# Attention and scores on opposite halves of TensorE's rows, with V made quad by quad

**Trace summary.** How to read it: one execution, slowest core, us unless ns; L and a number is a source line. 1 busy time by engine, 2 the same in 40 slices (tenths; PEclk the granted TensorE clock), 3 DMA queues, 4 the chain that set the end, 5 groups by cost and what they waited for, 6 DMA issues and landing times.

```text
span 1007.0 us, 35421 instructions
## 1 busy us (share of the span) xinstructions
PE 986.9 (98%) x11030; PEld 843.4 (84%) x11030; DVE 732.6 (73%) x3149; ACT 876.7 (87%) x3049; POOL 624.1 (62%) x909
## 2 busy tenths in 40 slices
PE   5899999999999999999999999999999999999998
PEld 4688888888888888888888888888888888888886
DVE  4777777777777777767777777877777777777764
ACT  4889889889888989888998898998888888899895
POOL 1666566656666656666666666665666565666563
PEclk9999999999999999999999999999999999999999
DMA  4000000000000000000000000000000000000000
GB/s 136 7 8 12 12 8 8 8 11 11 9 8 6 11 11 12 6 11 6 11 11 11 7 11 6 11 11 12 6 9 8 11 11 11 7 6 11 7 7 12
DMA packets 23505, 12.49 MB, mean 12 GB/s; under 512 B 4592, under 2 KB 22768, under 8 KB 23408
## 3 DMA queue, kind: packets, MB, share of 16 engines
q1 hardware_dynamic: 23408, 11.55, 4.8%
HBM read 7.35 MB, written 4.19 MB: 11 GB/s over the span
## 4 chain that ended last, share of the span: by engine, by line
PE 96%; ACT 1%; DMA 1%; DVE 1%; issue 1%; SPq 1%; DVEq 0%; ACTq 0%
PE ps_o L367 19%; PE ps_s L335 16%; PE ps_s L322 16%; PE ps_w L385 9%; PE ps_t L281 8%; PE ps_t L283 6%; PE ps_t L282 6%; PE ps_x L281 4%; PE ps_x L283 4%; PE ps_x L282 4%; PE ps_w L421 2%; PE ps_x L411 1%; PE ps_w L393 1%; DMA bv_b<-in_bv 1%; PE ps_x L429 1%
## 5 line engine op out<-in xcount | busy, mean ns | idle before, releaser
L798 POOL TENSOR_TENSOR p_sb<-p_sb,inv 128x256 f32<-128x256 f32 (+1 forms) x512 | 413.6, 829 | 295.3 <-DVE inv L527 295.3
L691 ACT ACTIVATE p_sb<-p_sb,low 128x128 f32<-128x128 f32 (+1 forms) x1024 | 457.2, 453 | 66.7 <-DVE low L536 66.2
L536 DVE CUSTOM_DVE_ANT_0 p_sb<-ps_s,mask 128x128 f32<-128x128 f32 (+1 forms) x1024 | 301.9, 351 | 131.8 <-PE ps_s L322 126.8
L691 ACT ACTIVATION_READ_ACCUMULATOR p_sb<-p_sb,low 128x1 f32 x1024 | 201.2, 196 | 0.0
L367 PE MATMUL ps_o<-pt_sb,v_sb 128*64 128x256 f32 (+1 forms) x2048 | 194.7, 332 | 0.2 <-DVE pt_sb L522 0.2
L367 PEld LDWEIGHTS ps_o<-pt_sb,v_sb 128*64 128x64 f32 x2048 | 126.8, 136 | 75.4 <-issue 37.9
L335 PE MATMUL ps_s<-ident,p_sb 128*128 128x128 f32 x1536 | 188.9, 273 | 0.2 <-DVE low L536 0.2
L322 PE MATMUL ps_s<-qk 64*64 64x128 f32 (+3 forms) x4096 | 171.7, 304 | 1.1 <-ACT qk L703 1.0
L335 PEld LDWEIGHTS ps_s<-ident,p_sb 128*128 128x128 f32 x1536 | 170.8, 140 | 0.9 <-issue 0.7
L281 PE MATMUL ps_t<-xt_hi,wqk_hi 128*128 128x256 f32 x512 | 158.7, 310 | 5.3 <-ACT qk L703 5.3
L283 PE MATMUL ps_t<-xt_hi,wqk_lo 128*128 128x256 f32 x512 | 144.9, 283 | 0.0
(11 more groups left out here) (85 smaller groups left out, 1383.4 us busy)
## 6 DMA issues: line engine op xcount, KB each, us to landing
xin<-in_x SPq DMA_DIRECT2D x64, 64.0 KB, 2.3
out<-res SPq DMA_DIRECT2D x64, 64.0 KB, 2.1
wqt<-in_wq_t SPq DMA_DIRECT2D x2, 256.0 KB, 3.3
wkt<-in_wk_t SPq DMA_DIRECT2D x2, 256.0 KB, 4.6
wv_f<-in_wv SPq DMA_DIRECT2D x1, 512.0 KB, 6.7
bv_b<-in_bv SPq DMA_DIRECT2D x1, 512.0 KB, 8.2
wo_f<-in_wo SPq DMA_DIRECT2D x1, 512.0 KB, 4.0
lvt<-in_leaf_values_t SPq DMA_DIRECT2D x1, 128.0 KB, 2.8
```

What stands on the lines that cost most here:

```text
L536: last = V.tensor_tensor_reduce(p_sb[p % PBUF][:, h, lo:hi], ps_s[p % 2][h][:, lo:hi], mask[:, lo:hi], 1.0, MASKED, ALU.add, ALU.min, low[ ...
L691: last = A.activation(p_sb[p % PBUF][:, h, lo:hi], p_sb[p % PBUF][:, h, lo:hi], ACT.Exp, bias=low[p % LBUF][:, h, t:t + 1], scale=-1.0, ac ...
L798: last = G.tensor_tensor(s[:, :, lo:hi], s[:, :, lo:hi], r[:, :, t:t + 1].to_broadcast([P, 2, hi - lo]), ALU.mult)
```

**Starting point.**

| what | value |
| --- | --- |
| median of 3 runs | 1008.89 us (1006.43 to 1009.08) |
| profiled execution: time, span | 1008.84 us, 1007.0 us |
| PE (TensorE matmul) busy | 986.9 us, 98% |
| PEld (weight loads, beside PE) busy | 843.4 us, 84% |
| ACT (ScalarE) busy | 876.7 us, 87% |
| DVE (VectorE) busy | 732.6 us, 73% |
| POOL (GpSimd) busy | 624.1 us, 62% |
| chain of waits that ended last | PE 96%, ACT 1%, DMA 1%, DVE 1%, issue 1% |
| scores (L322) in that chain | 16% |
| attention (L367) in that chain | 19% |
| scores (L322): matmul instructions | 4096, mean 304 ns |
| attention (L367): matmul instructions | 2048, mean 332 ns |
| transposed probabilities (L335) | 1536, mean 273 ns |
| mean granted TensorE clock | 0.996 |

**Computes.**

```python
x = L0_attn_residual                              # (32, 256, 128)
xn = _layernorm(x, axis=-1)
# attention, 16 heads of 64
Q = jnp.einsum('hmd,bsm->bshd', W_Q, xn) + b_Q
K = jnp.einsum('hmd,bsm->bshd', W_K, xn) + b_K
V = jnp.einsum('hmd,bsm->bshd', W_V, xn) + b_V
QK = jnp.einsum('bqhd,bkhd->bhqk', Q, K)
QK_masked = jnp.where(causal, -jnp.inf, QK)       # a query sees no later key
soft = jax.nn.softmax(QK_masked / math.sqrt(D_HEAD), axis=-1)
attn = jnp.einsum('bhqk,bkhd->bqhd', soft, V)
attention = jnp.einsum('em,bqe->bqm', W_O, attn.reshape(b, q, 1024)) + b_O
# tree of depth 8: 255 gates, 256 leaves
gate = sigmoid((xn @ Wq.T) @ routers.T)
leaf_prob = product of gate or 1 - gate along each path
tree = (leaf_prob @ leaf_values) @ Wout_w.T + Wout_b
out = x + attention + tree
```

**Change tried.** Attention is cut by halves of the keys' partitions. While rows 64 to 127 make the scores of the second head of both pairs, rows 0 to 63 attend with the keys on their partitions; then TensorE waits until those sums are done and they change over, the scores of pair 0 standing ahead of that wait. Both kinds of product are issued interleaved. The attention products take only those queries that see a block of 64 keys. V is made for a quad (256 columns, both tiles in one bank) instead of for one tile and 512 columns. V and the transposed xn have one buffer each instead of two, the products of the tree in bank ps_x and their neighbours on ScalarE and VectorE are reordered, and the V weights are rounded and split in the first slots instead of before them. VectorE masks and ScalarE exponentiates by head instead of by pair. TensorE's loop has one row as its body, those of the other engines two as before.

```diff
-    VH = 512
-    VQ = QT * E // VH
     WP = 512 // P
     QUADS = PAIRS // 2
+    VH = E // QUADS
     SLOTS = BATCH * QUADS
-    LOOP = 2 * QUADS
-    FIRST, START = -1, 2 * QUADS
-    TURNS = (SLOTS - START) // LOOP - 1
-    END = START + TURNS * LOOP
-    PLOOP = 2 * LOOP
+    FIRST, FIRST_ROW = -1, 2
...
-        xt_hi = [sb(f"xt_hi{i}", [DM, SEQ], f32r) for i in range(2)]
-        xt_lo = [sb(f"xt_lo{i}", [DM, SEQ], f32r) for i in range(2)]
-        v_sb = [sb(f"v_sb{i}", [P, QT, E]) for i in range(2)]
+        xt_hi = sb("xt_hi", [DM, SEQ], f32r)
+        xt_lo = sb("xt_lo", [DM, SEQ], f32r)
+        v_sb = sb("v_sb", [P, QT, E])
...
-        def run(eng, slot):
-            for q in range(FIRST, START):
+        def run(eng, slot, rows):
+            turns = (BATCH - FIRST_ROW - 1) // rows
+            for q in range(FIRST, FIRST_ROW * QUADS):
                 slot(q, None)
-            with eng.Fori(0, TURNS) as turn:
-                for q in range(START, START + LOOP):
-                    slot(q, turn)
-            for q in range(END, LAST + 1):
+            with eng.Fori(0, turns) as turn:
+                for q in range(FIRST_ROW * QUADS, (FIRST_ROW + rows) * QUADS):
+                    slot(q, (turn, rows))
+            for q in range((FIRST_ROW + turns * rows) * QUADS, LAST + 1):
                 slot(q, None)
...
-            def scores(p, turn):
-                i = p % 2
-                wait(pe, qk_kept, p + 1, turn, PLOOP)
-                if p == 1:
+            def await_scores(q, turn):
+                if q == 0:
                     pe.wait_ge(wqk_split, 4)
                 for h in range(2):
-                    wait(pe, pt_kept[h], p - 2 * (T_LAG + 1) + 1, turn, PLOOP)
+                    wait(pe, pt_kept[h], 2 * (q - T_LAG), turn, PAIRS)
+                    if q <= T_LAG:
+                        wait(pe, low_made[h], 2 * q, turn, PAIRS)
+                wait(pe, qk_kept, 2 * q + 2, turn, PAIRS)
                 pe.sem_inc(scores_begun, 1)
-                for products in FIRST_TILE, SECOND_TILE:
-                    for c, queries, keys, at in products:
-                        for h in range(2):
-                            d = slice(h * DH, (h + 1) * DH)
-                            last = nc.tensor.matmul(ps_s[i][h][c * HALF:(c + 1) * HALF, at + keys[0]:at + keys[1]],
-                                                    qk[i][d, 0, queries * HALF:(queries + 1) * HALF],
-                                                    qk[i][d, 1, keys[0]:keys[1]], start=True, stop=True)
-                            if products is SECOND_TILE:
-                                last.then_inc(s_done, 1)
+            def scores(p, h, products):
+                i = p % 2
+                d = slice(h * DH, (h + 1) * DH)
+                for c, queries, keys, at in products:
+                    last = nc.tensor.matmul(ps_s[i][h][c * HALF:(c + 1) * HALF, at + keys[0]:at + keys[1]],
+                                            qk[i][d, 0, queries * HALF:(queries + 1) * HALF],
+                                            qk[i][d, 1, keys[0]:keys[1]], start=True, stop=True)
+                    if products is SECOND_TILE:
+                        last.then_inc(s_done[h], 1)
...
-            def attend(q, turn):
-                b, n = q // QUADS, 2 * (q % QUADS)
-                if n == 0:
-                    wait(pe, v_kept, VQ * (b + 1), turn, 2 * VQ)
-                if q == 0:
-                    pe.wait_ge(lw_kept, 1)
+            SEEN_BY = (((0, 0, HALF), (0, P, 2 * P), (1, P, 2 * P)), ((0, 0, 2 * P), (1, 3 * HALF, 2 * P)))
+            def await_attending(q, turn):
+                b = q // QUADS
+                wait(pe, v_kept, min(q + 1, SLOTS), turn, QUADS)
                 for h in range(2):
-                    wait(pe, pt_kept[h], 2 * q + 2, turn, PLOOP)
-                wait(pe, at_split, q, turn, LOOP)
-                for j in range(2):
-                    for k, (lo, hi, c) in enumerate(((0, 2 * P, 0), (2 * P, 3 * P, P))):
-                        for h in range(2):
-                            col = (2 * (n + j) + h) * DH
-                            last = nc.tensor.matmul(ps_o[h * DH:(h + 1) * DH, j * SEQ + c:(j + 1) * SEQ],
-                                                    v_sb[b % 2][:, k, col:col + DH],
-                                                    pt_sb[(2 * q + j) % TBUF][:, h, lo:hi],
-                                                    start=(j == 0 and k == 0), stop=(k == 1),
-                                                    skip_group_check=True)
-                last.then_inc(pv_done, 1)
+                    wait(pe, pt_kept[h], 2 * q + 2, turn, PAIRS)
+                wait(pe, at_split, q, turn, QUADS)
+                pe.sem_inc(attending_begun, 1)
+            def change_over(q, turn):
+                wait(pe, half_attended, 2 * (q + 1), turn, 2 * QUADS)
+                pe.sem_inc(attending_begun, 1)
+            def attend(q, j, r, i):
+                n = 2 * (q % QUADS)
+                k, lo, hi = SEEN_BY[r][i]
+                keys = slice(r * HALF, (r + 1) * HALF)
+                for h in range(2):
+                    col = (2 * (n + j) + h) * DH
+                    last = nc.tensor.matmul(ps_o[h * DH:(h + 1) * DH, j * SEQ + lo:j * SEQ + hi],
+                                            v_sb[keys, k, col:col + DH],
+                                            pt_sb[(2 * q + j) % TBUF][keys, h, k * P + lo:k * P + hi],
+                                            start=(j == 0 and r == 0 and i == 0),
+                                            stop=(r == 1 and i == len(SEEN_BY[r]) - 1), skip_group_check=True)
+                    if j == 1 and i == len(SEEN_BY[r]) - 1:
+                        last.then_inc(pv_done if r else half_attended, 1)
+            def quarters(q, turn):
+                o = q - V_LAG
+                if is_quad(q):
+                    await_scores(q, turn)
+                if is_quad(o):
+                    await_attending(o, turn)
+                for p in range(2):
+                    if is_quad(q):
+                        scores(2 * q + p, 1, FIRST_TILE)
+                    if is_quad(o):
+                        attend(o, p, 0, 0)
+                        attend(o, p, 0, 1)
+                    if is_quad(q):
+                        scores(2 * q + p, 1, SECOND_TILE)
+                    if is_quad(o):
+                        attend(o, p, 0, 2)
+                if is_quad(q):
+                    scores(2 * q, 0, FIRST_TILE)
+                    scores(2 * q, 0, SECOND_TILE)
+                if is_quad(o):
+                    change_over(o, turn)
+                    attend(o, 0, 1, 0)
+                    attend(o, 0, 1, 1)
+                if is_quad(q):
+                    scores(2 * q + 1, 0, FIRST_TILE)
+                if is_quad(o):
+                    attend(o, 1, 1, 0)
+                if is_quad(q):
+                    scores(2 * q + 1, 0, SECOND_TILE)
+                if is_quad(o):
+                    attend(o, 1, 1, 1)
...
-            def values(b, j, turn):
-                if j == 0:
-                    wait(pe, xt_split, b + 1, turn, 2)
+            def values(b, n, turn):
+                if n == 0:
+                    wait(pe, xt_split, b + 1, turn, 1)
+                elif n == 1:
+                    wait(pe, leaft_split, b, turn, 1)
+                    if b == 0:
+                        pe.wait_ge(v_kept, 1)
+                elif n == 2:
+                    wait(pe, tanh_made, b + 1, turn, 1)
                 else:
-                    wait(pe, v_kept, VQ * b + j, turn, 2 * VQ)
-                if j == 2:
-                    wait(pe, leaft_split, b, turn, 2)
-                if j == 3:
-                    wait(pe, tanh_made, b + 1, turn, 2)
-                t, c = j // (E // VH), j % (E // VH)
-                r = slice(t * P, (t + 1) * P)
-                if b == 0 and j == 0:
+                    wait(pe, v_kept, QUADS * b + n, turn, QUADS)
+                if b == 0 and n == 0:
                     pe.wait_ge(wv_split, 1)
-                split_product(ps_x[:], xt_hi[b % 2][:, r], xt_lo[b % 2][:, r], wv_hi[:, c * VH:(c + 1) * VH],
-                              wv_lo[:, c * VH:(c + 1) * VH]).then_inc(v_done, 1)
+                c = slice(n * VH, (n + 1) * VH)
+                for t in range(QT):
+                    r = slice(t * P, (t + 1) * P)
+                    last = split_product(ps_x[:, t * VH:(t + 1) * VH], xt_hi[:, r], xt_lo[:, r], wv_hi[:, c],
+                                         wv_lo[:, c])
+                last.then_inc(v_done, 1)
             def slot(q, turn):
                 b, n = q // QUADS, q % QUADS
-                if is_quad(q):
-                    scores(2 * q, turn)
-                    scores(2 * q + 1, turn)
-                if is_quad(q - V_LAG):
-                    attend(q - V_LAG, turn)
+                quarters(q, turn)
```

(161 more changed lines are left out.)

123 lines of the change are left out of this document (61 added, 62 removed).

**Forecast.** The prediction took TensorE, 98% busy, to bound the kernel. Its terms, -18 (products) + 9 (change-over) + 1 (V by quads) - 1.5 (V weights) = -9.5 us from 1008.89, gave 999 us, 8 in 10 between 973 and 1033 us.

**Effect.** The edit cost 10.2% of the run time.

| | before | after |
| --- | --- | --- |
| median | 1008.44 us (1006.43 to 1009.08, 4 runs) | 1109.86 us (1109.24 to 1112.94, 4 runs) |
| profiled span | 1007.0 us | 1108.4 us |
| PE busy | 986.9 us | 1030.5 us |
| ACT busy | 876.7 us | 868.1 us |

The kernel became slower by 10.16%: ratio 1.1016, 95% interval 1.0989 to 1.1042.

A forecast was written before the change was run, and what follows sets the result against it.

The forecast's parts named there:

- the first one: Whole kernel: TensorE, busy for 98% of the span, bounds it, so the change counts only as far as it shortens TensorE's stretches.
- Fewer columns, more instructions, 18 us saved: Scores and attention: 1280 columns instead of 1408, 72 instructions instead of 48, 2.57 us instead of 2.71 a quad, 18 us saved.
- The price of 29 ns for an instruction: Scores and attention: each instruction costs 29 ns beyond its columns, so 18 a tile cost 0.52 us.
- The change-over, 0.07 us a quad: Rows 64 to 127 idle until the first half's sums land: 0.05 to 0.3 us a quad, likeliest 0.07, 9 us lost.
- The rival: Scores and attention: 72 instructions at 39 ns each take 2.81 us, kernel about 1030 us; chance of slower by over 0.3%: 0.40.
- V by quads, 1 us: V's products: as many columns as before, but the bank turns over within a slot through ScalarE and VectorE, 1 us lost.
- V's weights taken off the start, 1.5 us: Kernel start: removes most of the 1.92 us that TensorE waits for ScalarE at 16.63 us, 1.5 us saved.

**Why the prediction was wrong.**

The prediction was 999 us (973 to 1033), faster with a chance of 0.50. The changed kernel took 1109.86 us, 101 us more than before.

The step that failed is the first one, that TensorE bounds the kernel and so only its own stretches count; the sum had no term for the waits that the change joined. TensorE was 98% busy in the kernel before, but a ring (a chain of work through another engine that has to close once a slot) was hidden right under it: from a slot's start, over scores, mask, exponentials and the copy of the next quad's Q and K. In the kernel before, that copy for the second pair ended at 512.82 us, with the next slot at 512.94 and the second pair's scores, the first work that needed it, another 0.6 us later. The change made a slot's first product wait for both pairs, and the ring set the pace.

**The main cause is this joint wait at the slot's start, in front of scores and attention alike.** With only the wait for the second pair's Q and K moved in front of that pair's scores, the changed kernel took 1049.23 us: 60.6 us of the 101.7 gone (1109.86 less the 1008.14 that the kernel before took beside the variants). Where the wait holds TensorE, a slot is the ring plus a hand-over, the time from ScalarE's end to TensorE's first product:

- In the slot at 504.63 us the ring is 7.60 us (to ScalarE's end at 512.23). ScalarE stands idle for 1.31 us of it until masked scores come, and for 0.37 us until attention ends. In the kernel before, ScalarE still had exponentials of the slot before to do in that time, and the roundings of the tree's leaves and gates stood at the slot's head. Now the roundings are in the ring: the two slots of a row that hold them last 8.5 to 8.6 us, the other two 8.03 and 8.2 us. What they add was read from these lengths, not tried apart.
- The hand-over is 0.43 us, more than half of it because satisfied waits of attention stood behind the one that came last. With only the order of the two groups turned, so that the waits of the scores came last, the changed kernel took 1080.66 us, 29.2 us less, and the hand-over 0.20 us. This is a part of the 60.6 us, not an addition. The Trainium skill ("Perfetto Trace Analysis", Per-engine timelines, Sequencer-only Instruction) says that the profiler shows only the execution of such an instruction and neither its wait nor the propagation of its semaphore. The trace agrees: in the chain the hand-over appears as a piece "issue" of 0.42 us at 512.24. All such pieces together are 1% of the chain before and 18% after; the hand-overs are somewhat more than a quarter of these 200 us, and the rest are pieces of 0.35 us and less elsewhere, many of them in front of ScalarE's steps.

The wait in itself is not expensive. Put into the kernel before, it cost 13.1 us (1021.22 us), since most slots of TensorE were longer than the ring there. So the 60.6 us belong to the wait together with the new order of the work, and which part of that order made it dear wasn't tried apart.

The other terms of the sum:

- *Fewer columns, more instructions, 18 us saved.* Right in kind. Of the 2.83 us that scores and attention take in a slot, 0.42 us are the change-over, and the products take 1.17 + 1.24 = 2.41 us, 0.30 us less than the 2.71 us before. These hold 64 of the 72 instructions, as eight stood in the 0.42 us; with the change-over's wait put ahead of those eight, all 72 took 2.85 - 0.42 = 2.43 us. The price of 29 ns for an instruction beyond 1.60 ns a column was too high: (2.43 - 2.05) / 18 is 21 ns. The rival, that each of the 72 instructions takes at least 39 ns, so 2.81 us, is refuted.
- *The change-over, 0.07 us a quad.* The second failed step: it is 0.42 us, 54 us over 128 quads, outside the 0.05 to 0.3 us that the prediction allowed, and eats all of the 0.30 us (38 us). The guess came from how long one matmul is drawn in the profile (0.28 us), and leaves out the signal from the sums back to TensorE's sequencer, which came 0.39 us after the last issue, and the wait's own step. With the wait placed ahead of the scores meant to cover it, the kernel took 1050.64 us against 1049.23: the scores had covered nothing, since what is done in that time on one half of the rows leaves the other half with its whole share still to do. The sum of both terms is +0.12 us a quad, 15 us, where the prediction had -9. With the halves of the rows undone, and the pairs waited for one by one, the kernel took 1026.36 us: 22.9 us less than with the moved wait. Beside the 15 us, three quads that attend alone after the last scores cost about 3.8 us by halves, which the prediction left out, and about 2.5 us are a stretch of lower granted clock (0.57) in the profiled execution with the moved wait, which isn't shown to be a cost of the halves.
- *V by quads, 1 us.* Too low. 18.2 us remain in V by quads, the single buffers, the new orders and the one-row loop (1026.36 against 1008.14). Nearly all of it is in the first slot of each row, 8.18 us on average instead of 7.65. The wait of V's weight loads for the split of the tree's leaves, whose bank V shares, accounts for 8.6 us of waiting in that kernel. The rest wasn't isolated.
- *V's weights taken off the start, 1.5 us.* Half right and without effect: the wait there fell from 1.92 to 1.02 us, but the first scores began at 17.39 instead of 17.54 us, because they now waited for the second pair as well; with that wait moved they began at 15.60 us.

In all: 60.6 us the joint wait, 22.9 us the halves of the rows with the change-over, 18.2 us the rest; the steps are in the order in which they were undone.

**What to carry to other kernels.**

An engine that is 98% busy can hide a ring through other engines that closes only just in time; before waits are joined or moved ahead on it, measure each ring from its start to the last release it needs. Put each wait directly in front of the first work that needs it, and where several must stand together, the one that comes last at the end. A change-over inside an accumulation costs the full time of landing and signalling on the half that changes, 0.42 us here, so compare it with the columns saved before splitting.

**What the runs showed of the hardware.**

- Products of 64 x 64 on opposite halves of TensorE's rows, issued interleaved, do run beside each other: 40 instructions, 640 columns on each quarter, in 1.17 us (1.83 ns a column, against 1.60 ns with the full array in the transposes of the kernel before).
- A semaphore from the sums of one half of the rows to the first product of the other half adds 0.42 us to a slot, both with and without other products in that time (2.83 and 2.85 us in all). From the last issue of the first half to the first of the second 0.52 us pass, 0.39 of them until the signal.
- A release by ScalarE reaches TensorE's first product in 0.15 to 0.20 us where one semaphore instruction takes the wait; with two more behind it, of satisfied waits and an increment, it takes 0.43 us. The three start 0.14 to 0.15 us apart.
- After 1.50 us of idle time near the end, TensorE's granted clock was 0.57 over 7.90 us in one execution and 1.00 in another with the same idle time.
